# Attention and ternary FFN block on 8 cores: paired value products, stacks ahead of the maxima, rings that run on across trips

## The chip, the cores and the metric

The kernel runs on the 8 cores of one Trainium2 chip. Each core has its own engines: TensorE (PE, matmuls), VectorE (DVE), ScalarE (ACT), GpSimd (POOL) and SyncE (SP, which here only issues transfers), each with its own queue of instructions and tied to the others by semaphores. The metric is the device time of one execution in microseconds (us), that of the slowest core. The cores share nothing but the weights; each has 2 of the 16 sequences.

## What is computed

One transformer block on `x` of shape (16, 1024, 256), with 16 heads of 16 columns, in float32:

```python
qkv = layernorm(x) @ W_qkv + b_qkv                     # per head: q, k, v of 16 columns
attn = softmax(where(causal, q @ k.T / 4, -inf))       # (16, 16, 1024, 1024)
x = x + layernorm((attn @ v) @ W_out + b_out)
Wq = clip(round(W / (mean(|W|) + 1e-5)), -1, 1)        # W1 and W2
x = x + layernorm(relu(layernorm(x) @ Wq1.T + b1) @ Wq2.T + b2)
```

## The kernel before

**Trips.** A core's two sequences go through four straight lists of items, the trips `opening`, `first`, `last` and `closing`. The attention of sequence 0 stands in `first` and that of sequence 1 in `last`; around it, each trip interleaves the projections of the next sequence and the output projection and FFN of the one before. `PLAN` says for each of these items at which place ("slot") among the 192 attention products of the trip it stands. All engines walk the same list, each doing its own part of an item, so the list is the order of every engine's queue.

**Attention.** Heads go in 4 groups of 4, and each group's queries in 2 chunks of 512 columns. A chunk has steps over key tiles of 128 rows: 4 in chunk 0 (steps 0 to 3), 8 in chunk 1 (steps 4 to 11). The last four steps of a chunk lie on the diagonal and use only the last 512, 384, 256 and 128 columns. A step is
- four products (`st`, one for each head, L1362) into the three banks of `ring_a`,
- four exponentials on ACT (L1077) into one buffer of `probs`, of which there are three (`PT`), taken by step number modulo 3,
- on the diagonal a mask on POOL (L1004),
- one value product (`pv`, L1378) of the four heads into the one bank `acc`, which stands two steps (`PV_LAG`) behind. In the trace it is eight matmul instructions, since float32 takes two for each.

A chunk's finished `acc` is copied out (`take`), transposed and divided (`ot`).

**Scores for the maxima.** Softmax needs the maximum of each row ahead of the exponentials, so other products (`s`, L1399) make the scores once more into the banks of `ring_d`, and DVE reduces each (L1170). DVE splits the negated maxima in three bf16 parts (`split`), PE transposes them (`nm`, L1407), DVE copies them to `nmT` (L1197), and SP transfers them into rows 96 to 98 of `qst` (L879, `stack_max`). The first product of a chunk waits for that transfer (`max_stacked`).

**Stacks.** q and k are split in three bf16 parts, and each group and chunk has its products of parts stacked along the contraction rows of `qst` and `kst`. A stack is 13 transfers of SP: 12 from `qc` and `kc` (L809) and one from constants (L801). The scores of that group and chunk wait for all 13. The chunk 1 stack of the next group has its first 6 transfers in front of this group's chunk 1 maxima, and the other 7 behind them, in every group but the first of the trip `first`. Ahead of a stack SP waits until the products that last used the buffer are done, and for groups 2 and 4 also for the parts of q and k (`wait_ql`), which are made from the projections `qk` by ACT, DVE and POOL in turn; POOL makes the low part (`ql`, L785) three slots behind `qk`.

**Rings.** `ring_d` has four banks in `opening` and `first` (the fourth is `facc`), and three in `last` and `closing`; its items are `s`, `nm`, `ot`, the projections and transposes. Each trip starts at bank 0 (`place`), and its first users, one for each bank, wait for every take of all trips before (`free`; `wait_a_free` for `ring_a`). Later users wait for the user as many back as there are banks:

```python
        def free(self, what, taken, item, buffers):
            n = self.index[what][item]
            if n < buffers:
                return self.base[taken]
            return self.done(taken, *list(self.index[what])[n - buffers])
```

At the end of `opening` small products on the identity (`warm`) stand between the score products.

Of the kernel before, what the change touches and what calls it, by code (L numbers as in the profile page):

```python
# [39 lines left out]
P = 128  # L40
BANK = 512
# [22 lines left out]
CHUNK_STEPS = (4, 8)  # L64

# [95 lines left out]
        ("qk", 1): (27, 33, 36, 37),  # L161
# [30 lines left out]
def trip(name, units, chunks):  # L192
# [105 lines left out]
    for m in range(n_slots):  # L298
        if has_b:
# [3 lines left out]
            if j == GROUP - 1:  # L303
                items.append(("mask", g, s))
                if p >= PV_LAG:
                    items.append(("pv", *sequence[p - PV_LAG]))
                elif name == "last":
                    items.append(("pv", -1, p - PV_LAG + last_steps))
        elif m < PV_LAG:
            items.append(("pv", -1, m - PV_LAG + last_steps))  # L310
        items += slots[m]
    return items

# [44 lines left out]
def transformer_block(nc, x, w_qkv, b_qkv, w_out, b_out, w1, b1, w2, b2, out):  # L358
# [62 lines left out]

    COUNTED = ("d", "d_take", "a_claim", "a", "a_act", "a_dve", "hi", "ql", "ln_x", "ln_c")
# [4 lines left out]
    class Segment:  # L427
# [13 lines left out]
        def step(self, g, s):  # L441

            return self.ib * NG * NS + (self.steps[g, s] if g >= 0 else g * NS + s)

# [22 lines left out]
        def place(self, what, item, buffers):  # L467

            return self.index[what][item] % buffers
# [14 lines left out]
    with ctx:  # L484
# [138 lines left out]

        def ln_count(seg, ln, d, piece):
# [29 lines left out]
        def wait_a_free(eng, seg, claim):  # L654

            n = seg.index["a_claim"][claim]
            if n < AR:
                need(eng, a_taken, seg.base["a_act"])
                need(eng, a_taken_dve, seg.base["a_dve"])
            else:  # L660
                wait_a_taken(eng, seg, *list(seg.index["a_claim"])[n - AR])
# [162 lines left out]
        def _(sp):  # L824
# [104 lines left out]
        def _(pool):  # L929
# [33 lines left out]
            def work(seg):  # L963
                for item in seg.items:
# [30 lines left out]
                    elif kind == "mask":  # L995
# [3 lines left out]
                        if kt >= CT * c:  # L999
                            off = P * kt - BANK * c  # L1000
                            diag = probs[seg.step(g, s) % PT][:, :, off:off + P]
# [41 lines left out]
        def _(act):  # L1043
            def work(seg):
                for item in seg.items:
# [21 lines left out]
                    elif kind == "st":  # L1067
# [9 lines left out]
                        nc.scalar.activation(probs[seg.step(g, s) % PT][:, j, off:BANK], bank[:, off:BANK], ACT.Exp,  # L1077
# [235 lines left out]
        def _(pe):  # L1313
            pe.wait_ge(const_pool, N_CONST)

            def rows_product(bank, i, lhs_hi, lhs_lo, cols, w_hi, w_lo, f0, lo_taken):
# [9 lines left out]
            def work(seg):  # L1326
                for item in seg.items:
                    kind, *key = item
                    if item in seg.index["d"]:

                        bank = ring_d[seg.place("d", item, DR[seg.name])]
                        need(pe, d_taken, seg.free("d", "d_take", item, DR[seg.name]))
# [31 lines left out]
                    elif kind == "pv":  # L1364
# [12 lines left out]
                        for j in range(GROUP):  # L1377
                            mm = nc.tensor.matmul(acc[QUAD * j:QUAD * j + HD + 1, off:BANK], v[:, kt, GROUP * (g % NG) + j, 0:HD + 1],  # L1378
                                                  probs[seg.step(g, s) % PT][:, j, off:BANK], start=(kt == 0), stop=(kt == CT * (c + 1) - 1))
# [160 lines left out]
```

## Time and profile before

| | |
|---|---|
| median of 3 runs | 424.81 us (424.25 to 425.27) |
| the profiled execution, its own time | 424.79 us |
| its span on the slowest core (core 1) | 423.2 us; the other cores 417.4 to 422.5 |
| busy on core 1 | PE 381.6, DVE 327.7, ACT 267.6, POOL 178.9 us |
| `first` starts, `last` starts, `closing` starts | about 54, 200 and 368 us into the span |

The span runs from a core's first to its last instruction. Busy time counts when an engine works, not whether that work is on the path that sets the end; SP's issuing of transfers is not counted as busy. In the timeline, a time in brackets is how long the engine stood idle before the instruction, with what ended it. Matmuls are pipelined, so one can be shown to start before the one ahead of it ends.

### The profile page before, as it was taken

The page shows a single profiled execution, that of the slowest core. Times are in us where ns is not written, and L with a number is a line of the kernel's source. Part 1 is how long each engine was busy: PE and PEld are TensorE (multiplying, and loading weights), DVE is VectorE, ACT ScalarE, POOL GpSimd, SP SyncE. Part 2 cuts the span into 40 slices and gives each one's busy share as a digit, 9 for nine tenths or more (in the row PEclk, how much of TensorE's full clock was granted, in tenths as well). Part 3 has the DMA queues.
Part 4 walks back from the last instruction along what each step waited for, and adds up shares of the span by engine and source line. Part 5 has one row for each costly group of instructions (what it writes and reads, how often), then busy time and mean ns, then how long its engine had stood idle before and what let it go on. Part 6 is the DMA issues. An engine that isn't in the chain of part 4 may idle for free.

```text
span 423.2 us, 10933 instructions; the slowest of 8 cores (417.4 to 423.2 us)
## 1 busy us (share of the span) xinstructions
PE 381.6 (90%) x2943; PEld 231.2 (55%) x2943; DVE 327.7 (77%) x705; ACT 267.6 (63%) x586; POOL 178.9 (42%) x274
## 2 busy tenths in 40 slices
PE   6678789999999999999998989999999998797991
PEld 6566444444346455433574445656666652287891
DVE  2969886899999768798878888898877856466663
ACT  1534047766977686686658875855666758648761
POOL 5790215286885624302215634114543335514342
PEclk9989969999999999999999999999999999998997
DMA  6753270022121002202230131024201000100011
GB/s 171 213 119 84 59 184 15 0 77 79 29 58 54 21 8 83 67 1 81 78 102 0 28 87 41 3 78 121 61 3 50 2 3 2 51 2 0 3 51 50
DMA packets 27826, 23.49 MB, mean 56 GB/s; under 512 B 6474, under 2 KB 27402, under 8 KB 27770
## 3 DMA queue, kind: packets, MB, share of 16 engines
q1 hardware_dynamic: 27418, 22.34, 18.8%
q8 instruction: 28, 0.46, 0.5%
q0 software_dynamic: 352, 0.46, 0.5%
q14 instruction: 28, 0.23, 0.2%
HBM read 7.74 MB, written 2.10 MB: 23 GB/s over the span
## 4 chain that ended last, share of the span: by engine, by line
PE 58%; DVE 11%; SPq 9%; issue 7%; POOL 6%; DMA 4%; ACT 4%; DVEq 0%; ACTq 0%; POOLq 0%
PE acc L1378 11%; PE ring_a L1362 11%; PE ring_d L1399 10%; SPq L809 8%; PE ring_a L1493 5%; PE facc L1508 5%; PE ring_d L1322 4%; DVE pm L1170 3%; DMA qst<-factors 3%; PE ring_d L1455 3%; DVE stats L1292 2%; PE facc L1399 2%; POOL rstd L1018 2%; PE ring_d L1439 2%; DMA bqk_col<-L_attn_b_qkv 2%
## 5 line engine op out<-in xcount | busy, mean ns | idle before, releaser
L1077 ACT ACTIVATE probs<-ring_a 128x512 f32<-128x512 f32 (+3 forms) x384 | 168.9, 493 | 83.7 <-PE ring_a L1362 82.3
L1170 DVE TENSOR_REDUCE pm<-ring_d 128x1 f32<-128x512 f32 (+3 forms) x256 | 157.6, 653 | 19.5 <-PE ring_d L1399 18.2
L1362 PE MATMUL ring_a<-qst,kst 99*128 99x512 bf16 (+3 forms) x384 | 120.2, 332 | 3.2 <-ACT probs L1077 2.7
L1399 PE MATMUL ring_d<-kst,qst 128*128 128x128 bf16 (+4 forms) x491 | 93.5, 276 | 9.5 <-DMA qst<-factors 3.3
L1004 POOL TENSOR_SCALAR_AFFINE_SELECT probs<-probs 128x512 f32<-128x512 f32 x64 | 42.3, 662 | 96.3 <-ACT probs L1077 95.4
L1378 PE MATMUL acc<-probs,v 128*17 128x512 f32 (+3 forms) x768 | 80.4, 491 | 0.2
L1399 PEld LDWEIGHTS ring_d<-kst,qst 128*128 128x128 bf16 (+1 forms) x491 | 38.3, 99 | 54.1 <-issue 41.4
L1362 PEld LDWEIGHTS ring_a<-qst,kst 99*128 99x128 bf16 x384 | 36.0, 98 | 43.9 <-issue 33.4
L1170 DVE TENSOR_REDUCE pm<-facc 128x1 f32<-128x512 f32 (+3 forms) x48 | 31.5, 656 | 5.3 <-PE facc L1399 5.1
L1508 PE MATMUL facc<-w2T,h_hi 128*128 128x256 f32 x128 | 30.8, 322 | 3.5 <-DVE h_lo L699 3.0
L677 ACT ACTIVATE r<-ring_a,b_col 128x256 f32<-128x256 f32 x54 | 22.6, 469 | 17.4 <-PE ring_a L1493 16.9
L1015 POOL TENSOR_SCALAR var<-mv 128x2 f32<-128x2 f32 (+1 forms) x20 | 6.4, 321 | 59.5 <-DVE mv L1299 59.3
L699 DVE TENSOR_TENSOR h_lo<-r,h_hi 128x512 fp32r<-128x512 f32 x32 | 24.5, 765 | 5.8 <-ACT h_hi L691 5.6
L1508 PEld LDWEIGHTS facc<-w2T,h_hi 128*128 128x128 f32 x128 | 20.8, 192 | 9.2 <-issue 7.8
L1378 PEld LDWEIGHTS acc<-probs,v 128*17 128x17 f32 x768 | 13.0, 95 | 23.4 <-issue 21.7
L1508 PE MATMUL facc<-w2T,h_lo 128*128 128x256 f32 x128 | 25.5, 280 | 0.0
L1292 DVE BATCH_NORM_STATS2 stats<-y 128x6 f32<-128x256 f32 x48 | 17.9, 416 | 4.8 <-POOL y L712 3.3
L1399 PE MATMUL facc<-kst,qst 128*128 128x128 bf16 (+4 forms) x85 | 18.5, 289 | 1.6 <-DMA qst<-factors 1.0
L1018 POOL TENSOR_TENSOR rstd<-var,half_neg 128x2 f32<-128x2 f32 (+1 forms) x22 | 19.8, 900 | 0.0
L1508 PEld LDWEIGHTS facc<-w2T,h_lo 128*128 128x128 f32 x128 | 19.7, 190 | 0.0
L689 POOL CAST h_hi<-r 128x512 fp32r<-128x512 f32 x16 | 10.2, 639 | 21.4 <-ACT r L677 14.2
L1341 PE MATMUL ring_a<-ident_bf 128*128 128x128 bf16 x205 | 16.4, 241 | 2.3 <-POOL ident_bf L939 2.3
(174 smaller groups left out, 604.3 us busy)
## 6 DMA issues: line engine op xcount, KB each, us to landing
qst<-qc SPq DMA_DIRECT2D x93, 64.0 KB, 3.1
kst<-kc SPq DMA_DIRECT2D x92, 64.0 KB, 3.0
xin<-x SPq DMA_DIRECT2D x4, 512.0 KB, 5.1
xin<-x SPq DMA_DIRECT2D x2, 1024.0 KB, 6.3
out<-y SPq DMA_DIRECT2D x3, 512.0 KB, 3.4
y<-L_ffn_W SPq DMA_DIRECT2D x1, 1024.0 KB, 9.6
vst<-L_attn_W_qkv SPq DMA_DIRECT2D x6, 128.0 KB, 6.3
hat_y<-L_ffn_W SPq DMA_DIRECT2D x1, 512.0 KB, 10.4
```

Source lines behind the costliest of these rows:

```text
L677: op = nc.scalar.activation(dst, src, ACT.Relu, bias=bias)
L699: ops.tensor_tensor(h_lo[:, u % HB, :, :], r[:, u % RB, :, :], h_hi[:, u % HB, :, :].bitcast(F32), ALU.subtract).then_inc(h_lo_done, 1)
L809: eng.dma_start(dst, src[heads, term, cols]).then_inc(done, 16)
L1004: nc.gpsimd.affine_select(out=diag, in_=diag, compare_op=ALU.is_ge, fill=0.0, base=0, pattern=[[0, GROUP], [1, P]], channel_multiplier=-1) ...
L1018: nc.gpsimd.tensor_tensor(rstd[:, e, 0:t], var[:, e, 0:t], half_neg[:, 0:t], ALU.pow).then_inc(ln_sems["rstd"][k], 1)
L1077: nc.scalar.activation(probs[seg.step(g, s) % PT][:, j, off:BANK], bank[:, off:BANK], ACT.Exp, scale=SCALE).then_inc(a_taken, 1)
L1170: nc.vector.tensor_reduce(pm[:, k0 // BANK, i, js[0]:js[-1] + 1], bank[:, 0:w * len(js)].rearrange("p (j w) -> p j w", w=w), AX_X, ALU.max ...
L1292: op = nc.vector.bn_stats(stats[:, e, i, :], src[:, t0 + i, :])
L1362: nc.tensor.matmul(bank[:, off:BANK], kst[g % 2][0:ROWS, j, P * kt:P * (kt + 1)], qst[g % 2][0:ROWS, c, j, off:BANK], start=True, stop=Tru ...
L1378: mm = nc.tensor.matmul(acc[QUAD * j:QUAD * j + HD + 1, off:BANK], v[:, kt, GROUP * (g % NG) + j, 0:HD + 1], probs[seg.step(g, s) % PT][:, ...
L1399: mm = nc.tensor.matmul(bank[:, n * w + x0:n * w + x1], qst[g % 2][0:rows, i // CT, j, P * (i % CT):P * (i % CT + 1)], kst[g % 2][0:rows, ...
L1508: mm = nc.tensor.matmul(facc[:, D * t:D * (t + 1)], h[:, u % HB, i, P * t:P * (t + 1)], w2T[:, f, :], start=(f == 0 and n == 0 and t == 0) ...
```

## The change

1. **Shared buffer, paired value products.** The last step of a chunk (3 or 11) has 128 columns; they go to columns 0 to 127 of the buffer of the step before it, which uses columns 256 to 511. Buffers are now counted by `buffer`, not by step. The value product of the step before the last moves one step back, so that the two stand directly behind each other.
2. **Stacks.** All 13 transfers of the next group's chunk 1 stack stand in front of the maxima's transfer, but for group 1.
3. **Rings.** Where two trips have as many banks, the second goes on at the bank where the first ended, and the first users of a trip wait for the last user of the same bank alone.
4. **Plan.** Two of the four projections `qk` of `last` stand at slots 30 and 34, before at 33 and 36.

```diff
-        ("qk", 1): (27, 33, 36, 37),
+        ("qk", 1): (27, 30, 34, 37),
...
+SHARING_STEPS, SHARED = (CHUNK_STEPS[0] - 1, sum(CHUNK_STEPS) - 1), 128
...
-                    items.append(("pv", *sequence[p - PV_LAG]))
+                    items += value_products(*sequence[p - PV_LAG])
...
+def value_products(g, s):
+    if s + 1 in SHARING_STEPS:
+        return []
+    return [("pv", g, s - 1), ("pv", g, s)] if s in SHARING_STEPS else [("pv", g, s)]
...
+    BUFFER_OF, STEPS_UP_TO = [], []
+    for name in ("first", "last"):
+        for _, s in unit_steps(ORDER[name]):
+            if s not in SHARING_STEPS:
+                STEPS_UP_TO.append(0)
+            BUFFER_OF.append(len(STEPS_UP_TO) - 1)
+            STEPS_UP_TO[-1] = len(BUFFER_OF)
...
-            return self.index[what][item] % buffers
+            return (self.index[what][item] + self.start(what)) % buffers
+        def start(self, what):
+            banks = {"d": DR, "a_claim": dict.fromkeys(NAMES, AR)}.get(what)
+            if banks is None or self.name == NAMES[0]:
+                return 0
+            front = self.front()
+            if banks[front.name] != banks[self.name]:
+                return 0
+            return (SIZE[front.name][what] + front.start(what)) % banks[self.name]
...
+        def last_user(self, what, item, buffers):
+            n = self.index[what][item]
+            if n >= buffers:
+                return self, list(self.index[what])[n - buffers]
+            if self.name == NAMES[0]:
+                return None
+            front, place = self.front(), self.place(what, item, buffers)
+            banks = DR[front.name] if what == "d" else buffers
+            users = [user for user in front.index[what] if front.place(what, user, banks) == place]
+            return (front, users[-1]) if users else None
...
+        def columns(s, first, last=BANK):
+            shift = BANK - SHARED if s in SHARING_STEPS else 0
+            return slice(first - shift, last - shift)
...
-                            before = STACKS if g == 0 and not has_c else STACKS // 2
+                            before = STACKS // 2 if g == 1 else STACKS
...
-                        if j == 0:
-                            need(act, pv_step, seg.step(g, s) - PT + 1)
+                        if j == 0 and s not in SHARING_STEPS and seg.buffer(g, s) >= PT:
+                            act.wait_ge(pv_step, STEPS_UP_TO[seg.buffer(g, s) - PT])
...
-                    need(pe, d_taken, seg.free("d", "d_take", item, DR[seg.name]))
+                        wait_d_free(seg, item)
```

## Rows read from the trace of the kernel before

**Rows 1.** The page: busy time of the engines, and PE's granted clock in 40 slices.

```profile
PE 381.6 (90%) x2943; PEld 231.2 (55%) x2943; DVE 327.7 (77%) x705; ACT 267.6 (63%) x586; POOL 178.9 (42%) x274
...
PEclk9989969999999999999999999999999999998997
```

**Rows 2.** The cores: span in us and mean granted clock.

```profile
core 1: 423.2 us, clock 0.976
...
core 3: 422.3 us, clock 0.976
```

**Rows 3.** PE's waits on core 1: us in total, times, longest.

```profile
PE ring_d L1399 <- DMA qst<-factors: 3.3, 4, 1.6
```

**Rows 4.** PE's waits on core 3.

```profile
PE ring_d L1399 <- DMA qst<-factors: 2.9, 3, 2.2
```

**Rows 5.** PE's timeline, core 1, start of `first`: start, us, engine, line [idle before].

```profile
55.54 1.22 PE L1399 MATMUL ring_d<-kst,qst 96*128 96x256 bf16 x5 [1.53 <-DVE pm L1170]
...
68.88 0.38 PE L1362 MATMUL ring_a<-qst,kst 99*128 99x512 bf16 x1
```

**Rows 6.** PE's timeline, core 3, first product of chunk 1.

```profile
67.72 0.38 PE L1362 MATMUL ring_a<-qst,kst 99*128 99x512 bf16 x1 [1.16 <-DMA qst<-nmT]
```

**Rows 7.** SP's queue, core 3, the maxima of group 0.

```profile
64.41 0.73 SPq L879 DMA_DIRECT2D qst<-nmT  x1
```

**Rows 8.** SP's queue, core 1: maxima (L879), constants (L801), a stack's start (L809).

```profile
63.45 0.76 SPq L801 DMA_DIRECT2D qst<-factors  x1
...
133.82 0.75 SPq L879 DMA_DIRECT2D qst<-nmT  x1
...
139.49 0.75 SPq L801 DMA_DIRECT2D qst<-factors  x1
...
171.83 0.76 SPq L879 DMA_DIRECT2D qst<-nmT  x1
...
176.40 0.75 SPq L801 DMA_DIRECT2D qst<-factors  x1
...
203.55 0.75 SPq L879 DMA_DIRECT2D qst<-nmT  x1
...
238.83 0.61 SPq L809 DMA_DIRECT2D qst<-qc  x1
```

**Rows 9.** PE's timeline, core 1, at the maxima, the stacks and the moved projection.

```profile
137.69 0.59 PE L1362 MATMUL ring_a<-qst,kst 99*128 99x512 bf16 x2
...
141.91 0.38 PE L1399 MATMUL ring_d<-kst,qst 96*128 96x512 bf16 x1 [0.87 <-DMA qst<-factors]
...
177.56 0.39 PE L1362 MATMUL ring_a<-qst,kst 99*128 99x512 bf16 x1
...
178.73 0.38 PE L1399 MATMUL facc<-kst,qst 96*128 96x512 bf16 x1 [0.78 <-DMA qst<-factors]
...
210.61 0.82 PE L1362 MATMUL ring_a<-qst,kst 99*128 99x512 bf16 x3
...
227.22 0.38 PE L1399 MATMUL ring_d<-kst,qst 96*128 96x512 bf16 x1 [1.07 <-DVE rest L1230]
...
230.33 0.82 PE L1455 MATMUL ring_d<-xT_hi,wqkv_hi 128*128 128x512 f32 x2
...
249.51 0.38 PE L1399 MATMUL ring_d<-kst,qst 128*128 128x128 bf16 x4 [1.60 <-DMA qst<-factors]
```

**Rows 10.** The chain that ended last, core 1, value products: start, us, what.

```profile
128.80 0.56 PE acc L1378 x8
...
130.68 0.34 PE acc L1378 x8
...
368.37 0.82 PE acc L1378 x16
```

**Rows 11.** PE's timeline, core 1, a product in front of a value product.

```profile
128.42 0.38 PE L1362 MATMUL ring_a<-qst,kst 99*128 99x512 bf16 x1
128.73 0.63 PE L1378 MATMUL acc<-probs,v 128*17 128x256 f32 x8
```

More of the change, by code:

```diff
@@ L443, in step, with buffer @@
             return self.ib * NG * NS + (self.steps[g, s] if g >= 0 else g * NS + s)
+        def buffer(self, g, s):
+            return BUFFER_OF[self.step(g, s)]
         def diagonal(self, g, s):
@@ L467, in place, with front @@
         def place(self, what, item, buffers):
-            return self.index[what][item] % buffers
+            return (self.index[what][item] + self.start(what)) % buffers
[7 more added lines that the diff above has]
+            return (SIZE[front.name][what] + front.start(what)) % banks[self.name]
+        def front(self):
+            return Segment(NAMES[NAMES.index(self.name) - 1], self.ib - 1)
+        def last_user(self, what, item, buffers):
[8 more added lines that the diff above has]
+            return (front, users[-1]) if users else None
     def need(eng, semaphore, value):
@@ L654, in wait_a_free @@
         def wait_a_free(eng, seg, claim):
[L656 to L661, printed above, removed]
+            last = seg.last_user("a_claim", claim, AR)
+            if last:
+                wait_a_taken(eng, last[0], *last[1])
         def relu(eng, seg, item):
@@ L1000, in work @@
                             off = P * kt - BANK * c
-                            diag = probs[seg.step(g, s) % PT][:, :, off:off + P]
+                            diag = probs[seg.buffer(g, s) % PT][:, :, columns(s, off, off + P)]
                             wait_a_taken(pool, seg, "st", g, s, GROUP - 1)
@@ L1072, in work @@
                         bank = ring_a[seg.place("a_claim", item, AR)]
-                        if j == 0:
-                            need(act, pv_step, seg.step(g, s) - PT + 1)
+                        if j == 0 and s not in SHARING_STEPS and seg.buffer(g, s) >= PT:
+                            act.wait_ge(pv_step, STEPS_UP_TO[seg.buffer(g, s) - PT])
                         act.wait_ge(a_full, seg.done("a", *item))
-                        nc.scalar.activation(probs[seg.step(g, s) % PT][:, j, off:BANK], bank[:, off:BANK], ACT.Exp,
+                        nc.scalar.activation(probs[seg.buffer(g, s) % PT][:, j, columns(s, off)], bank[:, off:BANK], ACT.Exp,
                                              scale=SCALE).then_inc(a_taken, 1)
@@ L1314, in _, with wait_d_free @@
             pe.wait_ge(const_pool, N_CONST)
+            def wait_d_free(seg, item):
+                last = seg.last_user("d", item, DR[seg.name])
+                if last:
+                    pe.wait_ge(d_taken, last[0].done("d_take", *last[1]))
             def rows_product(bank, i, lhs_hi, lhs_lo, cols, w_hi, w_lo, f0, lo_taken):
@@ L1378, in work @@
                             mm = nc.tensor.matmul(acc[QUAD * j:QUAD * j + HD + 1, off:BANK], v[:, kt, GROUP * (g % NG) + j, 0:HD + 1],
-                                                  probs[seg.step(g, s) % PT][:, j, off:BANK], start=(kt == 0), stop=(kt == CT * (c + 1) - 1))
+                                                  probs[seg.buffer(g, s) % PT][:, j, columns(s, off)], start=(kt == 0), stop=(kt == CT * (c + 1) - 1))
                         mm.then_inc(pv_step, 1)
```

4 lines of the change are left out of this document (2 added, 2 removed).

## The prediction

> **What bounds the kernel now.** I read the page first, for the engine that is busiest: TensorE (PE) works 381.6 of 423.2 us [rows 1], so outside the first 54 us and the last 75, where it waits for the start and for the closing chain of norms, nearly every microsecond taken from it is won, and only idle time that it has now or gets anew counts. Then the cores: the profiled execution has core 1 as its slowest at 423.2 us, with core 3 at 422.3 [rows 2]; a gain on core 1 alone is worth 0.9. Then PE's waits, to see what its idle time is for: on both cores the score products wait for the transfer into qst from the constants (the thirteenth and last of a stack), 3.3 us in four waits on core 1 and 2.9 in three on core 3 [rows 3, 4]. Then PE's timeline, for where these are, and the queue of SyncE (SP), for why the stack was late. The median of the runs, 424.81, is the profiled execution's own 424.79; that is 1.6 us more than its span, and I carry the 1.6 over.
>
> **1. The rings go on (start of `first`).** The first score product after the trip's first attention product waits 1.53 us for VectorE (DVE) [rows 5]: `free` asks the first four users of ring_d for every take of the trip before, so PE stands until DVE has reduced all it has, and then DVE stands until PE has refilled. With a wait for the last user of the same bank alone, PE stays products ahead. It isn't worth 1.5 us on each core, since the maxima end the stretch. On core 3 the first product of the second chunk (L1362) waits for the maxima's transfer, 1.16 us, until 67.72 [rows 6]; SP issued that at 64.41 [rows 7], directly behind its thirteen stack transfers, which nothing in the change touches. So the floor there is 3.3 us after the issue. On core 1 the last stack transfer is issued at 63.45 and takes 0.76 [rows 8], so the floor is about 64.25 + 3.3 = 67.55, where the product now starts at 68.88 [rows 5]: gain 1.3 on core 1, 0 on core 3. The other bound is a landing without input transfers beside it: the constants issued at 139.49 free their product at 141.91, 2.4 later [rows 8, 9]; then 2.2 on core 1 and 0.9 on core 3. I take 1.3 and 0, the rows of this very place. In `last` and `closing` no wait of this kind is worth naming, so there the rings are costed at nothing.
>
> **2. The value products in pairs.** The matmuls stay as many, in another order. A value product of 256 columns (step 2 or 10) holds PE for 0.56 us, one of 128 (step 3 or 11) for 0.34, together 0.90; the one pair that already stands together, at the end of the program, takes 0.82 [rows 10]. Going over to value products costs too: a score product of 512 columns holds PE for 0.21 in front of another (two take 0.59, the last one 0.38) but for 0.31 in front of a value product (128.42 to 128.73) [rows 5, 9, 11]. So a pair saves 0.08 to 0.17; I take 0.17, since both costs are seen in rows. Of 16 chunks 15 get a new pair. One lies past 350 us, where PE waits for ScalarE (ACT) anyway, and two lie between SP's start on a stack and a product that will wait for SP (part 3), so 12 count: 2.0 us; bounds 1.0 (12 by 0.08) and 2.6 (15 by 0.17). The shared buffer adds no wait: ACT's first exponential of a step waits for the buffer three back, and the product that it reads stands in PE's queue behind the very value product that frees it. The wider step's mask gets one step more time.
>
> **3. Stacks in front of the maxima.** For the seven transfers behind the maxima SP takes 4.6 us where no issue is slow (172.59 to 177.15, end to end) and 5.7 where one is (134.57 to 140.24) [rows 8]. They move in front of the maxima in four places, groups 2 and 3 of `first`, 0 and 2 of `last`.
> (a) `first`, group 2: SP stands before 133.82 waiting for the maxima, which the seven now fill, so the stack is whole at least 0.8 us sooner (the maxima's own issue), likely 5. The wait of 0.87 at 141.91 goes [rows 9]. The maxima go out at most 1.5 us later, at 135.3, land at 137.5 and are wanted at 137.7 [rows 9]: nothing.
> (b) `first`, group 3: SP doesn't stand, so the stack gains only those 0.8, and the wait of 0.78 at 178.73 goes; but the maxima move from 171.83 to 176.4 and land at 178.6, where the product wants them at 177.56 [rows 8, 9]: a new wait of 1.0. The score product of 178.73 and all of PE stand behind it. Net a loss of 0.2.
> (c) `last`, group 0: maxima from 203.55 to 208.1, or 209.2 with a slow issue, landed 210.3 to 211.4, wanted at 210.61 [rows 8, 9]: 0 to 0.8. I take 0.6, nearer the slow case; no wait goes here.
> (d) `last`, group 2: the trip takes chunk 0 of groups 2 and 3 first, so the maxima of chunk 1 are wanted much later, and those of the next group wait for their own copy: nothing.
>
> **4. `qk` earlier in `last`.** PE's largest wait for a stack is 1.60 us at 249.51 [rows 9]. SP starts that stack at 238.83 [rows 8], when GpSimd (POOL) has the low part of K; this hangs on the product of 230.33 [rows 9], which moves up three places (33 to 30), and so do its split parts. From the product of 227.22 (place 29) to that of 230.33 it is 3.1 us for four places, from 210.61 (place 16) 19.7 for seventeen [rows 9]: three places are 2.3 to 3.5 us, and on POOL the low part then also stands in front of a mask and of a norm's variance. So the stack starts at least 2.3 sooner, over 1.6 by either, and the wait goes; 0.2 more that PE waits for DVE behind those splits goes with it, 1.8. The cost: the bank of ring_d (three here) is held while DVE is full; the place just before shows 1.07 of such a wait [rows 9], so this edit can cost 0 to 1.1. I take 0: the products that moved in between give DVE time.
>
> **The sum.** Core 1: 1.3 + 2.0 + 0.9 + 1.8 - 0.2 - 0.6 = 5.2, from 423.2 to 418.0, and 419.6 with the 1.6. Core 3: 0 + 2.0 + 2.9 + 0.2 - 1.0 - 0.6 = 3.5, its new waits at core 1's prices, from 422.3 to 418.8, and 420.4. I say **420.0 us**, between the two. A change under 0.2% (0.85 us) can't be told from none here.
>
> **Rivals.**
> - *The gains don't add up: chance 0.20, 421.5.* PE arrives sooner and finds DVE, busy 77% of the span [rows 1], or the bank held by the moved `qk`: 1.1 lost there and half of the waits at 141.91 and 249.51 (1.2) kept leave 5.2 - 2.3 = 2.9 on core 1, and less on core 3. For it: the 1.07 us wait. Against: while PE stands for a stack DVE empties its banks, so it has no backlog there.
> - *More than the sum: 0.12, 417.8.* Pairs at 2.6, the first trip at 2.2 and 0.9, no wait in (c).
> - *The clock falls after the new waits: 0.05, 423.8.* The granted clock has 6 tenths in the slice from 52.9 to 63.5 us, behind the wait of 1.53: PE went at 1.2 GHz for some of it; in the slice from 243.3 to 253.9, with the wait of 1.60, it has 9 or more [rows 1, 5, 9]. Half speed for 4 us costs 2; behind both new waits that is 4 of the 5.2. The rows speak more against it than for it. The Trainium skill, "TensorE: Matmul & The Clock Gate", section on psum-queue depth-cycling, has short idle times between groups of matmuls enough to make the clock oscillate; the first slice agrees, the second doesn't.
> - *Slower, the maxima land late behind a full queue: 0.06, 425.7.* The place is the first product of chunk 1 in (a) to (c). With thirteen stack transfers ahead instead of six they may take 4.6 us and not 2.2 from issue to landing; then they cost 2.2 in (a), 3.4 in (b) and 2.2 to 3.1 in (c), up to 8.7 in all against gains of 1.3 + 2.0 + 0.9 + 0.8 + 1.8 = 6.8, at 423.2 - 6.8 + 8.7 + 1.6 = 426.7, or 425.7 with (c) at its middle and half a microsecond of slack in (a). It decides from a landing time of some 4.1 us on. For it: 3.3 us on core 3 behind thirteen [rows 6, 7], though with 1 MB of input beside. Against: the constants of 139.49, last of thirteen, free their product after 2.4 [rows 8, 9]. The Trainium skill, "DMA: Bandwidth & Descriptors", section "Queues, rings and completion order", has a transfer's semaphore increment land only after every earlier write of that DMA engine; core 3's 3.3 us agrees with it.
> - *No change within 0.85: 0.07.* Parts 2 and 4 both nil: 5.2 - 3.8 = 1.4, less a wait of 1.0 for the moved bank.
>
> **How the numbers follow.** The forecast, 418.8 to 421.1, has 0.50, the first two rivals 0.32, the rest 0.18. The range of 8 in 10 reaches over those two, to 417.4 and 422.2. Faster by over 0.2%: 0.50 + 0.32 + 0.03 of the clock's = 0.85; same 0.08; slower 0.07.
>
> **What would show it.** Right: no wait at the first score product of `first`; runs of sixteen value matmuls at every chunk's end; no wait for the constants' transfer at 141 and 249; new waits for the transfer from nmT of about 1.0 and 0.6 us at the first product of chunk 1, in group 3 of `first` and group 0 of `last`; SP starting the stack of group 2 of `last` at least 2.3 us earlier against PE. Wrong: waits for nmT of 2 us or more, more waits for DVE at ring_d between 225 and 235, or a half clock in slices that had the full one.

## The result and the profile after

| | before | after |
|---|---|---|
| median of 16 runs | 425.25 us | 423.14 us |
| ratio | | 0.9953 [0.9937, 0.9970] |
| profiled execution, span of core 1 and of core 3 | 423.2 and 422.3 us | 418.3 and 418.3 us |
| its slowest core | core 1, 423.2 us | core 2, 421.4 us (before: 417.4) |
| its mean over the eight cores | 420.8 us | 419.6 us |
| mean over the eight cores and many executions | 421.28 us (20 executions, run beside e1 to e4) | 419.20 us (15) |

The change makes the kernel 0.47% faster, by 2.1 us; the forecast was 1.1%, 420.0 us. One of the 16 executions of the change took 441.7 us in the slower state of the chip, and such executions are left out of the ratios and means here and below.

On the two cores that the forecast argued with, its numbers came true, 418.3 us on each for 418.0 and 418.8, but by luck: these two had been the first and the third slowest of the execution before, and another core sets the time now. Core 2, for one, starts the attention 2.3 us later than before. In the sets of runs here the slowest core lay on average 1.9 to 2.9 us above the mean of the eight, so the mean of the eight says with less noise what an edit is worth, and it is what the comparisons below use. Its standard error is 0.11 and 0.15 us for the two sets in the table, and up to 0.26 for the others. It fell by 2.1 us. The sets come from different times and in part from different chips: the kernel before itself has 421.28, 421.07 and 420.56 in the three sets of experiments, so differences of less than about 0.7 us between kernels of different sets are not certain by the means alone. From a core's first attention product to its end, in the two traces, it is 367.38 us before and 365.85 after, 1.5 less.

Core by core, the profile after has:

```profile
core 1: 418.3 us, clock 0.985
core 2: 421.4 us, clock 0.973
core 3: 418.3 us, clock 0.985
```

The page of core 2, the slowest, answers to [rows 1]:

```profile
PE 380.1 (90%) x2943; PEld 234.7 (56%) x2943; DVE 326.4 (77%) x705; ACT 267.0 (63%) x586; POOL 180.0 (43%) x274
...
PEclk9697999999999999999999999999999999998997
```

On this core only the closing slices show less than 9 tenths from the start of `first` on (the 6 and the 7 lie before 42 us). That is not so on every core, and the clock has a part in the result. PE is granted 2.4 GHz or half of it, 1.2 GHz. Core 1 from 53 to 63 us, before and then after; the granted share is the number behind POOL's count:

```profile
53.00:63.00 10.00, 8.14 (x34) 3.77 (x33) 8.61 (x15) 4.77 (x11) 0.99 (x2) 0.66 0.73 187
...
53.00:63.00 10.00, 9.16 (x52) 3.93 (x51) 9.55 (x21) 5.83 (x14) 1.58 (x3) 1.00 0.78 170
```

Before, all eight cores wait 1.53 to 1.58 us at the start of `first` and six of them have half clock there (0.66 on two, which take 15.2 us for the first chunk, and 0.83 on four; the six cores other than the two at 0.66 take 13.9 to 14.3). After, one core has it. From 246 to 256 us cores 3 and 6 of the kernel before have 0.83, behind waits of 2.15 and 2.20 us for a stack; after, all have 1.00. In the closing three cores of either execution have less than the others and end 1 us later: before cores 1, 3 and 5, at 0.91 to 0.92 from the last attention product on, 56.3 to 56.5 us where the others take 55.3 to 55.4; after cores 2, 6 and 7, at 0.92, 56.3 us for 55.1 to 55.3.

PE's waits on core 1 answer to [rows 3] (us in total, times, longest):

```profile
PE ring_a L1421 <- ACT probs L1130: 3.6, 10, 0.6
...
PE ring_d L1458 <- DVE rest L1283: 2.1, 2, 1.1
...
PE ring_a L1421 <- DMA qst<-nmT: 1.5, 2, 0.8
```

The line that led before, 3.3 us for the transfer from the constants, is gone. In its place stand waits for ACT, for DVE behind the moved projection, and for the maxima's transfer. In the mean of the eight cores, between the first and the last attention product, PE's idle time did not fall at all:

| PE waits for (mean of 8 cores, us; waits over 0.15) | before | after |
|---|---|---|
| the constants' transfer, thirteenth of a stack | 3.08 | 0.24 |
| DVE, row maxima of scores (`pm`) | 2.71 | 2.15 |
| the maxima's transfer (from `nmT`) | 0.25 | 1.70 |
| DVE, third part of the split projection (`rest`) | 1.32 | 2.14 |
| ACT, exponentials (`probs`) | 2.64 | 3.45 |
| DVE, transposes of the attention (`aT_lo`) and copies of the maxima (`nmT`) | 0 | 0.68 |
| all of these waits there, other rows too | 10.91 | 11.14 |

Idle times under 0.15 us grew too, from 1.6 to 2.7 us in total. What fell is the time in which PE works, from 299.1 to 296.4 us.

PE's timeline of core 1, in the order of the parts of the change, answers to [rows 5, 9, 11]:

```profile
54.07 0.33 PE L1458 MATMUL ring_d<-kst,qst 96*128 96x256 bf16 x2
...
66.63 0.38 PE L1421 MATMUL ring_a<-qst,kst 99*128 99x512 bf16 x1 [0.62 <-DMA qst<-nmT]
...
126.31 0.71 PE L1421 MATMUL ring_a<-qst,kst 99*128 99x512 bf16 x3
126.85 0.39 PE L1458 MATMUL ring_d<-kst,qst 128*128 128x128 bf16 x4
127.80 0.32 PE L1421 MATMUL ring_a<-qst,kst 99*128 99x384 bf16 x1 [0.56 <-ACT probs L1130]
127.96 0.39 PE L1458 MATMUL ring_d<-kst,qst 96*128 96x128 bf16 x4
128.19 0.33 PE L1421 MATMUL ring_a<-qst,kst 99*128 99x384 bf16 x1
128.45 0.84 PE L1437 MATMUL acc<-probs,v 128*17 128x256 f32 x16
...
138.44 0.38 PE L1458 MATMUL facc<-kst,qst 96*128 96x512 bf16 x1
...
175.79 0.38 PE L1421 MATMUL ring_a<-qst,kst 99*128 99x512 bf16 x1 [0.84 <-DMA qst<-nmT]
...
207.58 0.61 PE L1421 MATMUL ring_a<-qst,kst 99*128 99x512 bf16 x2
...
234.27 0.38 PE L1458 MATMUL ring_d<-kst,qst 96*128 96x512 bf16 x1 [1.08 <-DVE rest L1283]
...
245.35 0.39 PE L1458 MATMUL ring_d<-kst,qst 128*128 128x128 bf16 x4
246.31 0.39 PE L1458 MATMUL ring_d<-kst,qst 96*128 96x128 bf16 x4 [0.40 <-DVE aT_lo L1274]
```

The wait of 1.53 us at the start of `first` is gone. The waits of 0.87 and 1.60 us for a stack are gone (138.44 and 245.35 start without one), and the new one for the maxima in group 3 is there with 0.84 us (175.79). The sixteen value matmuls stand together at 128.45. What the forecast did not have is the 0.56 us at 127.80, just ahead of them, and it took the 1.08 us at 234.27 as nothing.

SP's queue on core 1 answers to [rows 8]: maxima (L932), constants (L854), a stack's start (L862):

```profile
64.17 0.72 SPq L932 DMA_DIRECT2D qst<-nmT  x1
...
172.61 0.76 SPq L854 DMA_DIRECT2D qst<-factors  x1
173.47 0.75 SPq L932 DMA_DIRECT2D qst<-nmT  x1
...
204.97 0.75 SPq L932 DMA_DIRECT2D qst<-nmT  x1
...
232.05 0.61 SPq L862 DMA_DIRECT2D qst<-qc  x1
```

SP starts the stack of group 2 of `last` at 232.05, 6.8 us earlier on the clock of the span. The maxima of 173.47, directly behind thirteen stack transfers, let their product start at 175.79, 2.3 us later.

### The profile page after: what moved, and what is told of

It reads as the page before. It is cut to its first block, busy times and chain, and to the rows that moved or that the text cites. A ratio compares the mean times of both kernels' runs of the same rounds, so it can differ in the third digit from the quotient of the medians.

```text
span 421.4 us, 10914 instructions; the slowest of 8 cores (418.3 to 421.4 us)
## 1 busy us (share of the span) xinstructions
PE 380.1 (90%) x2943; PEld 234.7 (56%) x2943; DVE 326.4 (77%) x705; ACT 267.0 (63%) x586; POOL 180.0 (43%) x274
## 4 chain that ended last, share of the span: by engine, by line
PE 58%; DVE 10%; SPq 10%; issue 7%; POOL 6%; DMA 4%; ACT 4%; ACTq 0%; DVEq 0%; POOLq 0%
PE acc L1437 13%; PE ring_d L1458 11%; PE ring_a L1421 11%; SPq L862 8%; PE ring_a L1552 5%; PE facc L1567 4%; PE ring_d L1381 3%; PE ring_d L1514 3%; DVE stats L1345 2%; POOL rstd L1071 2%; PE facc L1458 2%; DVE pm L1223 2%; ACT probs L1130 2%; DMA qst<-nmT 2%; PE ring_d L1498 2%
## 5 line engine op out<-in xcount | busy, mean ns | idle before, releaser
L1421 PE MATMUL ring_a<-qst,kst 99*128 99x512 bf16 (+3 forms) x384 | 118.2, 327 | 7.0 <-ACT probs L1130 3.6
L1458 PE MATMUL ring_d<-kst,qst 96*128 96x512 bf16 (+4 forms) x484 | 92.7, 277 | 6.8 <-DVE rest L1283 2.1
L1437 PE MATMUL acc<-probs,v 128*17 128x512 f32 (+3 forms) x768 | 77.5, 490 | 0.1
L1458 PEld LDWEIGHTS ring_d<-kst,qst 96*128 96x128 bf16 (+1 forms) x484 | 37.2, 97 | 50.7 <-issue 39.0
L1437 PEld LDWEIGHTS acc<-probs,v 128*17 128x17 f32 x768 | 14.5, 96 | 21.7 <-issue 17.0
L1458 PE MATMUL facc<-kst,qst 96*128 96x128 bf16 (+4 forms) x92 | 18.3, 277 | 3.1 <-DMA qst<-qc 2.0
L1400 PE MATMUL ring_a<-ident_bf 128*128 128x128 bf16 x205 | 18.8, 261 | 2.3 <-POOL ident_bf L992 2.3
```

Of the source, the lines that this page charges most:

```text
L1421: nc.tensor.matmul(bank[:, off:BANK], kst[g % 2][0:ROWS, j, P * kt:P * (kt + 1)], qst[g % 2][0:ROWS, c, j, off:BANK], start=True, stop=Tru ...
L1458: mm = nc.tensor.matmul(bank[:, n * w + x0:n * w + x1], qst[g % 2][0:rows, i // CT, j, P * (i % CT):P * (i % CT + 1)], kst[g % 2][0:rows, ...
```

## The experiments

Ten kernels ran. Each is the changed kernel with the edit shown (e8 goes on from e7), but for the tenth, which is the kernel before with one part of the change. "Mean" is the mean span of the eight cores over the executions of a kernel; the ratio is against the kernel before, run beside it on the same chip. e1 to e4 ran in one set, e5 to e8 in a second, e9 and e10 in a third, with the kernel before at 421.28, 421.07 and 420.56 us.

| kernel | ratio [95%] | mean, us |
|---|---|---|
| the change | 0.9953 [0.9937, 0.9970] | 419.20 |
| e1 plan as before | 1.0008 [0.9992, 1.0024] | 421.10 |
| e2 one `qk` moved, not two | 0.9931 [0.9907, 0.9955] | 418.55 |
| e3 stacks as before | 0.9977 [0.9961, 0.9992] | 420.20 |
| e4 no sharing, no pairs | 0.9915 [0.9884, 0.9947] | 418.61 |
| e5 rings as before | 0.9963 [0.9942, 0.9984] | 420.15 |
| e6 shared buffer, not paired | 0.9921 [0.9896, 0.9946] | 418.32 |
| e7 best without pairs | 0.9907 [0.9878, 0.9937] | 417.29 |
| e8 e7 with four pairs in `last` | 0.9898 [0.9869, 0.9927] | 416.66 |
| e9 transposes later | 1.0021 [0.9998, 1.0043] | 421.26 |
| e10 pairs alone | 1.0058 [1.0028, 1.0088] | 422.75 |

**e1: the plan as before.**

```diff
-        ("qk", 1): (27, 30, 34, 37),
+        ("qk", 1): (27, 33, 36, 37),
```

> The changed kernel with the four projections of `last` back at slots 27, 33, 36 and 37. Theory (T): the moved projections won 1.5 us of waiting for the stack of group 2 and lost 1.05 us in a wait for DVE's split in front of the score product behind the third of them. So here the wait of 1.05 (slot 36, by DVE rest) is gone, the wait for the constants' transfer at the first score product of group 2 is back with 1.0 to 2.0 on each core, and the mean span of the eight cores is 0.3 to 0.7 longer than the changed kernel's. Rival (R1, DVE is full there, and any PE time saved is swallowed): the stretch from the first chunk 1 product of group 0 to the first product of group 1 stays at 35.6 us, and the span is 1.5 longer.

The waits went as expected, the time did not: 0.3 to 0.7 us were expected, and the mean is 1.9 above the change's, so that the whole gain of the change goes. The rival's 1.5 was nearer, but not its reason, since its stretch fell from 35.61 to 34.66 us. The wait for the stack is back on every core with 1.6 to 2.8 us, 2.0 in the mean (before 0.9 to 2.2, mean 1.5), longest on core 1:

```profile
247.46 0.59 PE L1458 MATMUL ring_d<-kst,qst 128*128 128x128 bf16 x4 [2.78 <-DMA qst<-factors]
```

The expectation left out the clock. Four of the eight cores have half clock behind this wait. The window 246:256 on core 1, which has it, and on core 5, which has not:

```profile
246.00:256.00 10.00, 8.43 (x63) 5.51 (x63) 5.35 (x13) 4.57 (x11) 1.83 (x3) 0.66 0.15 43
...
246.00:256.00 10.00, 9.69 (x93) 5.95 (x91) 8.55 (x22) 5.94 (x17) 4.31 (x10) 1.00 0.26 75
```

The first chunk of group 1 takes 16.14 us in the mean of the four cores with half clock and 14.12 in that of the other four, 15.12 together; with the early plan it takes 12.76, on every core with the full clock. So up to 1.0 of these 2.4 us is the clock (the waits of the four with half clock are also 0.3 longer).

**e2: only the third place of the plan back.**

```diff
-        ("qk", 1): (27, 30, 34, 37),
+        ("qk", 1): (27, 30, 36, 37),
```

> The changed kernel with slots 27, 30, 36 and 37: only the second projection moved. T: the stack of group 2 hangs on the second projection alone, so it stays early and there is no wait for it; the third projection stands where it stood, two slots later, and its split no longer holds a bank while DVE is full: the 1.05 us wait goes, and the span is 1.0 shorter than the changed kernel's on every core. Rival R1: the wait comes from the second projection or from DVE being full, so it stays or moves, and the span is the changed kernel's within 0.3.

The mechanism held, the size was less than the 1.0 expected: the mean falls by 0.65 us. The stack hangs on the second projection (30), which stays early; the 1.08 us wait for DVE belongs to the third, at 34, and is gone on all eight cores. On core 1 the product that waited at 234.27 goes without a wait:

```profile
232.49 0.62 PE L1514 MATMUL ring_d<-xT_lo,wqkv_hi 128*128 128x512 f32 x2
232.95 0.39 PE L1458 MATMUL ring_d<-kst,qst 96*128 96x512 bf16 x1
233.18 0.33 PE L1421 MATMUL ring_a<-qst,kst 99*128 99x384 bf16 x1
233.86 0.70 PE L1514 MATMUL ring_d<-xT_hi,wqkv_hi 128*128 128x512 f32 x2 [0.36 <-DVE pm L1223]
```

A third of the wait comes back as the 0.36 us of the last row.

**e3: the stacks as before.**

```diff
-                            before = STACKS // 2 if g == 1 else STACKS
+                            before = STACKS if g == 0 and not has_c else STACKS // 2
```

> The changed kernel with the order of stacks and maxima as before. T: the early stacks save two waits for constants (0.5 and 0.6 us in the mean over the cores) and cost one for the maxima (1.0) and small ones, so undoing them gives the same time within 0.3 us: the stretch from the first product to the first chunk 1 product of group 3 goes from 11.4 back to 10.3, and the next and the one before each grow by 0.5. Rival R2 (as predicted): worth 0.9 minus 0.2 and 0.6, so by itself nearly nil too, but with 0.6 in group 0 of `last`, which the changed kernel should then show and this one not.

The expectation, the same time within 0.3 us, missed: the stacks are worth 1.0 us in the mean. On core 1 the waits for the constants are back with 1.29 us in group 2 of `first`, and in group 3 with

```profile
175.68 0.38 PE L1458 MATMUL ring_d<-kst,qst 96*128 96x512 bf16 x1 [0.61 <-DMA qst<-factors]
```

Read from the stretches between the first products of successive chunks, in the mean of the eight, (a) is worth 0.93 us; (b) costs 1.06 by the wait for the maxima and gives 0.76 back, a loss of 0.3; in (c) the stretch is no longer with the early stack than without (10.56 and 10.80 us). These add up to 0.9.

**e4: neither shared buffer nor pairs.**

```diff
-SHARING_STEPS, SHARED = (CHUNK_STEPS[0] - 1, sum(CHUNK_STEPS) - 1), 128
+SHARING_STEPS, SHARED = (), 128
```

> The changed kernel without the shared buffer and with each value product at its own step. T: a pair saves PE 0.17 us, but the product that moved away had covered the time in which ACT frees the banks of ring_a; PE's waits for ACT's exponentials between 54 and 367 us fall from 3.45 (mean over the cores) to 2.6, and PE's work grows by 15 times 0.17: the mean span is 1.4 to 1.8 longer. Rival R3: the pairs' whole 2.2 counts (waits for ACT stay). Rival R1: DVE swallows it, and the span is the same within 0.3.

This is where the theory fell. It still had the pairs as a gain, if less than forecast, and expected 1.4 to 1.8 us more without them; the kernel without them is 0.6 us faster in the mean (four executions, a standard error of 0.26). The fall of the waits for ACT, from 3.45 to 2.55 us, was as expected.

**e5: the rings as before.**

```diff
-            return (self.index[what][item] + self.start(what)) % buffers
+            return self.index[what][item] % buffers
...
-                        wait_d_free(seg, item)
+                        need(pe, d_taken, seg.free("d", "d_take", item, DR[seg.name]))
```

(`wait_a_free` goes back in the same way.)

> The changed kernel with each trip's rings starting at bank 0 and their first users waiting for all takes of the trips before. T: only the first score product of `first` shows it: its wait of 1.5 us for DVE is back, and the stretch from the first product to the first chunk 1 product of group 0 goes from 13.4 back to 14.4 us (mean over the cores), no more, since the maxima's transfer ends that stretch when the wait is gone. Time 0.8 to 1.2 us over the changed kernel's. Rival R4 (the boundaries of `last` and `closing` matter too): 1.5 or more.

This held. The rings are worth 0.95 us in the mean, nearly all of it in the first chunk of `first`: the stretch from its first product to that of chunk 1 takes 14.23 us, with the rings 13.35, before 14.37. The wait is back, and half clock with it, on seven of the eight cores. How much of the 0.95 is the clock is not shown; the one core of this run with the full clock takes 12.82 us. The wait on core 1:

```profile
54.74 0.76 PE L1461 MATMUL ring_d<-kst,qst 96*128 96x256 bf16 x5 [1.58 <-DVE pm L1226]
```

**e6: the buffer shared, the value products in the old order.** This run tells apart whether the buffer or the order costs.

```diff
 def value_products(g, s):
-    if s + 1 in SHARING_STEPS:
-        return []
-    return [("pv", g, s - 1), ("pv", g, s)] if s in SHARING_STEPS else [("pv", g, s)]
+    return [("pv", g, s)]
```

> The changed kernel with the shared buffer kept, but each value product at its own step. T: the order costs what the pairs save, the shared buffer is worth nothing either way: as the kernel without pairs and without sharing, mean over the cores from the first product to the end 365.5 us within 0.3 (changed kernel 365.9), waits of PE for ACT's exponentials 2.6 us and not 3.5. Rival R5 (the shared buffer holds something up, such as an exponential that waits for both value products of a buffer): waits for ACT stay at 3.4, and the time is over the changed kernel's.

This held in the main. The buffer costs nothing (418.32, and 418.61 without it), and PE's waits for ACT are 2.6 us, with pairs 3.5; the order costs 0.9 us by the means, a little more than expected. In the traces it costs 0.8 between the first and the last attention product, where neither has more than one core with half clock in any chunk: the pairs take 1.2 us off the time in which PE works (297.6 to 296.4) and add 2.0 to its idle time (11.8 to 13.9, the short ones counted). By stretches it costs 0.34 us in chunk 1 of group 0 of `first` (23.36 for 23.02), 0.38 in chunk 0 of group 2 (11.91 for 11.53) and 0.27 in chunk 0 of group 1 of `last` (12.76 for 12.49), and gains 0.33, 0.29 and 0.22 in three later ones of `last` (34.51 for 34.84, 14.12 for 14.41, 27.70 for 27.92). The place at the end of group 1 in `first` shows how, on core 1, to be read beside the rows 126.31 to 128.45 above:

```profile
126.41 0.38 PE L1419 MATMUL ring_a<-qst,kst 99*128 99x512 bf16 x1
126.72 0.63 PE L1435 MATMUL acc<-probs,v 128*17 128x256 f32 x8
127.28 0.50 PE L1419 MATMUL ring_a<-qst,kst 99*128 99x384 bf16 x2
127.62 0.39 PE L1456 MATMUL ring_d<-kst,qst 128*128 128x128 bf16 x4
127.90 0.32 PE L1419 MATMUL ring_a<-qst,kst 99*128 99x384 bf16 x1
```

ACT does the same work in both kernels, 0.1 us apart. First e6, then the changed kernel:

```profile
126.17 0.60 ACT L1142 ACTIVATE xT_hi<-ring_d 128x512 fp32r<-128x512 f32 x1
126.67 0.60 ACT L1142 ACTIVATE xT_hi<-facc 128x512 fp32r<-128x512 f32 x1
127.17 1.04 ACT L1128 ACTIVATE probs<-ring_a 128x512 f32<-128x512 f32 x2
```

```profile
126.06 0.60 ACT L1144 ACTIVATE xT_hi<-ring_d 128x512 fp32r<-128x512 f32 x1
126.57 0.60 ACT L1144 ACTIVATE xT_hi<-facc 128x512 fp32r<-128x512 f32 x1
127.06 0.97 ACT L1130 ACTIVATE probs<-ring_a 128x512 f32<-128x512 f32 x2
```

Two copies delay the next exponentials, and with them the bank of `ring_a` that the next product wants. In e6 PE passes that time with the value product of 126.72; in the changed kernel that product has gone to 128.45, and PE stands 0.56 us. The next `first` projection (facc from wqkv_hi) starts 2.75 us after the first of these products in e6 (126.41 to 129.16) and 3.13 in the changed kernel (126.31 to 129.44).

Over the eight cores the pair itself saves what was forecast, or a little more: the two products take 0.44 and 0.33 us where they took 0.56 and 0.34, and the next item is 0.09 nearer. The steps in which the moved product used to stand grow by 0.3 to 0.7 us each: for ACT in most (0.66 us at slot 101 of `first`), in `last` also for DVE's parts of the transposes (0.56 at slot 52) and its copy of the maxima (0.40 at slot 110). At four ends of a chunk in `last` nothing grows, and the place gains 0.2 to 0.3 us; e8 keeps the pairs there.

**e7: the best that the runs point to without pairs.** e6 and e2 together, and part 3 only where it gained:

```diff
-                            before = STACKS // 2 if g == 1 else STACKS
+                            before = STACKS // 2 if g % 2 else STACKS
```

> Rings on, no pairs, slots 27, 30, 36 and 37, and early stacks in groups 0 and 2 alone (group 3 of `first` as before). T: from the run without pairs 0.75 less for the third projection; group 3 gives back its new wait for the maxima (1.0) against two waits for constants (0.8), so 0.2: mean from the first product to the end 364.6, and the time 421.3 to 422.3, 0.7 to 0.8% under the kernel before. Rival R1: some of it is swallowed again, 422.5 or more.

Its median is 420.81 us, better than the 421.3 to 422.3 expected, and its mean 1.0 us below e6. From the first product to the end it takes 363.8 us, where 364.6 was expected.

**e8: e7 with pairs at four places of `last`** (the ends of both chunks of group 1, and of chunk 0 of groups 2 and 3), where items of the FFN stand between the attention products in the place that the value product leaves.

```diff
+PAIRED = (("last", 1, 3), ("last", 1, 11), ("last", 2, 3), ("last", 3, 3))
...
-def value_products(g, s):
-    return [("pv", g, s)]
+def value_products(name, g, s):
+    if (name, g, s + 1) in PAIRED:
+        return []
+    return [("pv", g, s - 1), ("pv", g, s)] if (name, g, s) in PAIRED else [("pv", g, s)]
```

> As the kernel of the run beside it, with pairs only in `last` at the ends of chunks 0 and 1 of group 1 and of chunk 0 of groups 2 and 3, where FFN items stand in the vacated place. T: there PE has other work that neither ACT's banks nor DVE's bound, and a pair keeps its 0.17 to 0.3: 0.9 us under the kernel beside it in the stretches from the first chunk 1 product of group 1 on (34.8, 14.4 and 27.9 us to 34.5, 14.1 and 27.7). Rival R3 (a pair never pays): the same time as beside.

The mean falls by another 0.63 us, 0.16 for each pair (the forecast had 0.17). The four stretches that hold a pair shrink from 34.86 to 34.60, 14.38 to 14.15, 27.93 to 27.68 and 12.98 to 12.85 us, together by 0.87, which is the 0.9 expected and 0.22 for each pair. The median is the same 420.81, so by the time alone e7 and e8 can't be told apart; the cores' spans and the four stretches speak for e8.

**e9: the transposes later.** If ACT's two copies make the wait at the end of group 1, moving the transposes behind that place should take it away.

```diff
-        ("xT", 1): (98, 98),
+        ("xT", 1): (104, 104),
```

> The changed kernel with the two transposes of the next sequence (`xT` 1 of `first`) at slot 104 in place of 98, behind the pair at the end of group 1. T: the 0.56 us that PE waits for ACT at slot 102, where the value product stood before, comes from ACT being behind with these transposes' two copies of 0.6 us when the cover is gone; with the copies behind the pair the wait falls to 0.15 or less, and the stretch from the first product to the first chunk 1 product of group 2 goes from 11.9 to 11.4 or 11.5 us. Rival R1 (DVE or the score banks hold PE there): the stretch stays within 0.1 of 11.9.

The time missed its expectation: the stretch takes 14.36 us, with the change 11.91, and 11.4 or 11.5 was expected. The wait at slot 102 is gone, as the cause has it, and a smaller one for ACT comes one slot earlier, but the transposes now hold banks of `ring_d` where DVE has no time for them:

```profile
125.90 0.32 PE L1421 MATMUL ring_a<-qst,kst 99*128 99x384 bf16 x1 [0.17 <-ACT probs L1130]
...
134.03 0.33 PE L1458 MATMUL ring_d<-kst,qst 96*128 96x256 bf16 x2 [1.71 <-DVE xT_lo L1274]
```

This agrees with ACT's copies as the cause at this place. It is not a clean test of them, since the edit moves PE's own transposes too, and the place is not mended this way.

**e10: the pairs alone,** shared buffer and pairs put into the kernel before, nothing else changed.

> The kernel before with the shared buffer and the pairs alone (rings, stacks and slots as before). T: PE's work falls by 15 times 0.17, and the waits grow by as much or more, as PE comes sooner to everything that it waits for: the maxima of group 0, the stack of group 2 in `last`, and ACT's banks where the product had been the cover. Mean over cores and executions 421.0 to 421.8 (kernel before 421.2): no gain. As predicted (R3): 2.0 us less.

This is worse than the 421.0 to 421.8 expected: alone the pairs cost 2.2 us in the mean (422.75 for 420.56 beside it). Much of it goes to SP: PE comes sooner to products whose stack is no sooner there, and in group 2 of `last` the moved value product used to stand in front of the waiting one. On core 1, where the kernel before waits 1.60 us:

```profile
250.57 0.38 PE L1461 MATMUL ring_d<-kst,qst 128*128 128x128 bf16 x4 [2.72 <-DMA qst<-factors]
```

and at the place of e6's rows the same wait for ACT stands as in the changed kernel:

```profile
130.28 0.32 PE L1424 MATMUL ring_a<-qst,kst 99*128 99x384 bf16 x1 [0.56 <-ACT probs L1133]
```

In the mean of the eight, waits for the constants go from 3.08 to 4.62 us and those for DVE's maxima from 2.71 to 3.68. Some of the loss is the clock: in the first chunk of group 1 of `last` five cores have half clock, before two, and that chunk takes 16.1 us on these five and 14.4 on the other three.

## Why the prediction was wrong

The direction was right; the size was 2.3 times too large. Most of the excess is part 2, which was a loss and not a gain. Two other steps missed as well, in part 3 and part 4, where errors partly made up for one another. Each part by its own step, with its worth in the mean of the eight cores:

| part | forecast (core 1, core 3) | measured, mean of 8 |
|---|---|---|
| 1 rings | 1.3, 0 | 0.95 (e5) |
| 2 pairs | 2.0, 2.0 | -0.9 beside the rest (e6), -2.2 alone (e10) |
| 3 stacks | (a) 0.9, (b) -0.2, (c) -0.6 on core 1, together 0.1 | (a) 0.9, (b) -0.3, (c) 0.2; together 1.0 (e3), 0.9 by these stretches |
| 4 `qk` | 1.8 | 1.9 (e1), after 0.65 lost behind the third projection (e2) |

**The step that failed is part 2.** The forecast counted what PE is spared, and that is there: 0.2 us for a pair. It asked of other engines only whether the shared buffer adds a wait, and rightly found none (e6). The wait that it put at nothing was that of the old place. It did not ask what goes on while the value product runs at its old place. There the 0.56 us of PE's work covered the time in which ACT frees the next bank of `ring_a`, in which DVE empties `ring_d`, and in one place the last transfer of a stack. The cover went with the product; where nothing else fills its old place, PE can stand there for as long as the product ran: 0.56 us at stake for a saving of 0.2. [rows 10] gave the price of the move, [rows 9] showed PE and DVE nose to tail, and ACT's 63% busy share in [rows 1] was taken for ample, although ACT's work comes in clumps (two copies and an exponential in 1.6 us). None of the rivals had this mechanism: "the gains don't add up" put its loss on DVE's backlog. Its time, 421.5, is 1.6 us below the measured one, and its own sum, 2.9 us off 424.8, gives 421.9.

**Part 4: the term taken as 0 was 1.1.** The forecast gave 0 to 1.1 for the held bank and took 0, "the products that moved in between give DVE time". All eight cores show 1.08 or 1.09 us there in the changed kernel. It came with the third projection, four places behind the second, and not with the second, on which the stack hangs; e2 separates them. The stack's start itself moved as forecast or more, and the wait of 1.60 went. That the part still comes out at 1.9 is because the wait that it prevents is 2.0 us in the mean, up to 2.78 (e1), once the other parts bring PE there sooner, and because half clock follows it on four cores, up to 1.0 us in the mean. So the nearness of 1.8 and 1.9 is luck.

**Part 1: low on both cores.** The first product of chunk 1 starts at 66.63 us on core 1 (before 68.88 [rows 5]) and at 66.77 on core 3 (67.72 [rows 6]): 2.2 and 0.95, the upper bounds of the forecast; on core 1 its half clock before (0.66 from 53 to 63 us) is a part of it. It held to a landing of 3.3 us from the issue, which was the exception: in the changed kernel seven cores wait there for that transfer, six of them until 2.3 to 2.5 us after the issue and one until 3.1. In the mean of the eight this stretch is 1.0 us shorter.

**Part 3: (a) and (b) as forecast, (c) not.** (a) no wait at 138.44; (b) 0.84 us on core 1 and 1.0 in the mean (0.60 to 1.46), for a forecast of 1.0; (c) forecast 0.6, and there is no such wait on any core (207.58 on core 1, 2.6 us after the issue of 204.97), so the term of 0.6 was mis-sized and is nothing; (d) nothing. The rival in which the maxima land late behind a full queue is refuted: behind thirteen stack transfers they are there 2.3 us after their issue (173.47 to 175.79), where it needed 4.1. The Trainium skill, "DMA: Bandwidth & Descriptors", section "Queues, rings and completion order", was the rule behind that rival; no row here shows it to cost this transfer anything.

**The clock.** The forecast had the clock as a risk, behind the new waits. There it did not fall. It did fall behind the old ones, and taking these away gave it back, a gain that the forecast put at nothing. It read the clock on core 1 alone, where the slice with the wait of 1.60 us has the full one; cores 3 and 6 of the same execution have 0.83 from 246 to 256 us. Over the twelve traces (eight cores each): at the start of `first`, 19 of the 24 cores that wait 1.53 or 1.58 us there have half clock in the first chunk, and 6 of the 72 that wait 0.27. In the first chunk of group 1 of `last` it is 11 of the 24 with a wait of 0.9 to 2.9 us, and none of the 72 with 0.41 or less. No length divides the 11 from the 13: in e1 the core with 1.74 us has it and one with 2.23 has not.

**The base.** The sum was made on two of the slowest cores of one execution. Their excess over the mean, 2.4 and 1.5 us, was in good part the luck of the clock and of the waits, not of the start (their attention starts 0.2 us behind the mean or less). On core 1 the first chunk of `first` is 0.9 us over the mean at 0.66 of the clock, and the closing 0.5; on core 3 the first chunk of group 1 of `last` is 1.5 over it (15.91 for 14.39) and the closing 0.8. A slowest core is drawn again in each execution: 419.2 in the mean, 2.6 for the slowest core and 1.55 around the span give 423.3, and the measured median is 423.1.

**The rest.** The parts undone one by one add up to 1.9 + 1.0 + 0.95 - 0.9 = 2.95 us, the change as a whole brings 2.1. They are not independent. The pairs cost 2.2 us alone and 0.9 beside the other three, which take away waits that the pairs made longer. Which place gives back how much of the difference was not measured.

## What to carry to other kernels

Before you take work off the busiest engine's queue, or move it along, look at what the other engines finish while it runs: the instruction behind it, in its old place, must not need a bank, a buffer or a transfer that comes free only then. A saving of 0.2 us an occurrence is worth having only where other work fills the hole, so try it place by place and not as a rule for all (e8 against the change). And judge on all cores: what the slowest core of one execution shows may be what its start or its clock gave it. Read the granted clock of each of them behind a wait before you price the wait.

## What the runs showed of the hardware

- Matmuls of float32 behind bf16 ones cost about 0.1 us at the entry (a score product of 512 columns holds PE for 0.31 us in front of a value product, else 0.21 or 0.22), and a value product of 256 columns takes 0.44 us in front of another and 0.56 in front of a bf16 product. So each change of type costs about a tenth of a microsecond, which two products standing together pay once.
- In the traces before and after, one small transfer mostly takes 2.3 to 2.6 us from SP's issue until the waiting product starts, whether thirteen transfers of a stack were issued ahead of it or not. The 3.3 us of [rows 6, 7] came back on no core of the changed kernel (3.1 at most, at the same place), but e4 has one of 3.4.
- Half clock behind a wait of PE is a matter of chance here: 19 of 24 and 11 of 24 cores had it at two places with waits of 1.5 us and of 0.9 to 2.9, and only 6 of 72 and 0 of 72 where the wait was 0.41 us or less. The chunk took longer where the clock fell: 15.2 us for 14.1 at the first place (the kernel before, the two cores at 0.66 and the other six), 16.1 for 14.1 at the second (e1). In the closing, from the start of the last attention product, 27 of 96 cores were granted 0.91 to 0.92 and took 56.3 to 56.8 us; the other 69, with 0.94 or more, took 55.3 to 55.7.
- Eight cores with equal work and equal instructions end 3 us apart (418.3 to 421.4), and which core is last changes from one execution to the next. The three that draw the lower clock in the closing are 1 us slower by it.
